# W_out's turns, the constant row and the value-output products placed between the first scores

## The diff under test

The prologue ends with the prep rounds and unit 0's last piece. W_out's transposes (two pieces of four), the constant row and the value-output products (four pieces of four heads) are put after score halves 1 to 6 of the first batch, in three PSUM banks of their own; the first step waits for all seven. The constant row is no longer added to x1 of unit 0 before its store; x1 is stored and the next x loaded in the prologue, and the row is added to x1 of batches 0 and 1 just before their projection. The vectors u and w16 are formed as two sums over the eight pairs (16 output rows, 128 columns of a weight moving), copied and turned by two transposes; before, each pair was a product with two moving columns. The tile `probs_half` is cleared later, since it now holds a weight and a replicated bias for longer.

```diff
@@ -119,7 +119,9 @@


 FIRST_ORDER = [("weight", r) for r in range(7)] + [("prep", r) for r in range(3)] + [("weight", 7)] + \
-    [("prep", r) for r in range(3, PREP)] + [("weight", r) for r in range(8, 15)]
+    [("prep", r) for r in range(3, PREP)]
+LATE = [("turn", 0), ("turn", 1), ("row", 0)] + [("value", n) for n in range(4)]
+LATE_AT = {1: LATE[0:2], 2: LATE[2:3], 3: LATE[3:4], 4: LATE[4:5], 5: LATE[5:6], 6: LATE[6:7]}


 def misc_plan():
...
@@ -485,7 +491,10 @@

 def store_x1(sp, w, u, x1_dram):

-    sp.wait_ge(w.x1_made, u + 1)
+    if u:
+        sp.wait_ge(w.x1_made, u)
+    else:
+        sp.wait_ge(w.normed, 2)
     sp.dma_start(x1_dram[2 * u:2 * u + 2].rearrange("b q d -> q b d"), w.xt[:, :, :]).then_inc(w.x_out, 16)


@@ -541,13 +550,15 @@
         self.wQ = probs_half[:, 0:8 * D].rearrange("p (a n) -> p a n", a=8)
...
-        self.bVrep = [part(2, 1024, 4, S), part(3, 1024, 4, S)]
-        self.wsq, self.wsk = part(4, 1024, D), part(4, 1024 + D, D)
-        self.wsT = part(4, 1024 + 2 * D, 2, D)
+        self.woT = [part(3, 1024, 4, D), part(4, 1024, 4, D)]
+        self.bVrep = [probs_half[:, 8 * D:8 * D + 4 * S].rearrange("p (a n) -> p a n", a=4), part(2, 1024, 4, S)]
+        self.wsq, self.wsk = part(1, 1024, D), part(1, 1024 + D, D)
+        self.wsT = part(1, 1024 + 2 * D, 2, D)
         self.brow = probs[5][0:24, 1024:1152]
         self.bcol = part(5, 1152, 3, 8)
-        self.bQ, self.bb, self.bK = part(5, 1176, 8, 2), part(5, 1192, 8, 2), part(5, 1504, 8, 2)
+        self.bQ, self.bK = part(0, 1024, 8, H + 2), part(0, 1024 + 8 * (H + 2), 8, H + 2)
+        self.bb = part(5, 1192, 8, 2)
+        self.turned = probs[1][0:H, 1024:1024 + 2 * D]
         self.ones = part(5, 1208, S)
         self.bo = probs[5][0:1, 1308:1308 + D]
...
@@ -603,6 +620,8 @@
     sp.wait_ge(w.n2_out, 32)
     load_rows(sp, n2, 0, n2hi_dram, n2lo_dram, 0, rows_in)
     sp.wait_ge(f.pad_out, 16)
+    store_x1(sp, w, 0, x1_dram)
+    load_x(sp, w, 1, x)
     turn_c(sp, w, 0, c_dram)


@@ -657,11 +676,10 @@
     unit_scalar(act, w, 0, 5, f.unit(5))


-def last_scalar(act, f, VO):
-
-    for n in range(4):
-        act.wait_ge(f.w_ready, f.R_VO + n + 1)
-        act.copy(VO[:, 4 * n:4 * n + 4, 0, :], f.bank(f.R_VO + n, a=4)).then_inc(f.w_hi, 1)
+def late_scalar(act, f, VO, n):
+
+    act.wait_ge(f.late_ready, LATE.index(("value", n)) + 1)
+    act.copy(VO[:, 4 * n:4 * n + 4, 0, :], f.late(("value", n), a=4)).then_inc(f.late_hi, 1)


 def first_vector(dve, f, w, A_hi, A_lo):
@@ -710,27 +728,28 @@

 def small_vector(dve, f, w, u):

+    dve.wait_ge(f.small_ready, 1)
+    dve.tensor_copy(f.turned, f.bank(f.R_SMALL, H, 2 * D))
+    dve.tensor_scalar(w.kc[:, :], f.bank(f.R_SMALL)[0:S, 2 * D:2 * D + H], 0.125, None, ALU.mult).then_inc(f.small_out, 1)
     dve.wait_ge(f.w_ready, f.R_SMALL + 1)
-    dve.tensor_scalar(u[:, :], f.bank(f.R_SMALL)[:, 0:H], 0.125, None, ALU.mult)
-    dve.tensor_copy(w.w16[:, :], f.bank(f.R_SMALL)[:, H:2 * H])
-    dve.tensor_scalar(w.kc[:, :], f.bank(f.R_SMALL)[0:S, 2 * H:3 * H], 0.125, None, ALU.mult).then_inc(f.w_done, 1)
+    dve.tensor_scalar(u[:, :], f.bank(f.R_SMALL)[:, 2 * D + H:2 * D + 2 * H], 0.125, None, ALU.mult)
+    dve.tensor_copy(w.w16[:, :], f.bank(f.R_SMALL)[:, 2 * D + 2 * H:2 * D + 3 * H]).then_inc(f.w_done, 1)
     unit_vector(dve, w, 0, "c", f.unit(6))


-def last_vector(dve, f, w, VO):
-
-    unit_vector(dve, w, 0, "set", f.unit(7))
-    for n in range(2):
-        dve.wait_ge(f.w_ready, f.R_WOT + n + 1)
-        dve.tensor_copy(f.woT[n], f.bank(f.R_WOT + n, a=4)).then_inc(f.w_done, 1)
-    for n in range(4):
-        dve.wait_ge(f.w_hi, 4 + n + 1)
-        dve.tensor_tensor(VO[:, 4 * n:4 * n + 4, 1, :], f.bank(f.R_VO + n, a=4),
-                          VO[:, 4 * n:4 * n + 4, 0, :].bitcast(F32), ALU.subtract).then_inc(f.w_done, 1)
-    dve.wait_ge(f.w_ready, f.R_CONST + 1)
-    dve.tensor_copy(w.const_row[:, :], f.bank(f.R_CONST, S, D)).then_inc(f.w_done, 1)
-    dve.wait_ge(f.w_done, f.R_CONST + 1)
-    unit_vector(dve, w, 0, "const", None)
+def late_vector(dve, f, w, VO, piece):
+
+    kind, n = piece
+    if kind == "value":
+        dve.wait_ge(f.late_hi, n + 1)
+        dve.tensor_tensor(VO[:, 4 * n:4 * n + 4, 1, :], f.late(piece, a=4),
+                          VO[:, 4 * n:4 * n + 4, 0, :].bitcast(F32), ALU.subtract).then_inc(f.late_done, 1)
+        return
+    dve.wait_ge(f.late_ready, LATE.index(piece) + 1)
+    if kind == "turn":
+        dve.tensor_copy(f.woT[n], f.late(piece, a=4)).then_inc(f.late_done, 1)
+    else:
+        dve.tensor_copy(w.const_row[:, :], f.late(piece, S, D)).then_inc(f.late_done, 1)
@@ -777,47 +796,55 @@
     turn(5)


-def small_tensor(pe, f, w, prep_read):
+def small_tensor(pe, f, w, ident, prep_read):

     bank_free(pe, f, prep_read, "weight", f.R_SMALL)
     pe.wait_ge(f.b_cleared, 4)
     pe.wait_ge(f.wQ_in, 16)
     pe.wait_ge(f.consts, 3)
+    both = f.bank(f.R_SMALL, H, 2 * D)
+    for n, (bias, weight) in enumerate(((f.bQ, f.wK), (f.bK, f.wQ))):
+        columns = bias.rearrange("r a n -> r (a n)")
+        for p in range(8):
+            pe.matmul(both[:, n * D:(n + 1) * D], columns[:, H * p:H * (p + 1)], weight[:, p, :],
+                      start=(p == 0), stop=(p == 7))
     small = f.bank(f.R_SMALL)
-    for p in range(8):
-        pe.matmul(small[:, 2 * p:2 * p + 2], f.wK[:, p, :], f.bQ[:, p, :], start=True, stop=True)
-        pe.matmul(small[:, H + 2 * p:H + 2 * p + 2], f.wQ[:, p, :], f.bK[:, p, :], start=True, stop=True)
-    pe.matmul(small[0:S, 2 * H:3 * H], f.ones, f.bb.rearrange("r p a -> r (p a)"), start=True, stop=True)\
-        .then_inc(f.w_ready, 1)
+    pe.matmul(small[0:S, 2 * D:2 * D + H], f.ones, f.bb.rearrange("r p a -> r (p a)"), start=True, stop=True)\
+        .then_inc(f.small_ready, 1)
+    pe.wait_ge(f.small_out, 1)
+    for n in range(2):
+        last = pe.transpose(small[:, 2 * D + (1 + n) * H:2 * D + (2 + n) * H], f.turned[:, n * D:(n + 1) * D], ident[0:H, 0:H])
+    last.then_inc(f.w_ready, 1)
     pe.wait_ge(f.w_done, f.R_SMALL + 1)
     unit_tensor(pe, w, 0, 6, f.unit(6))


-def last_tensor(pe, f, w, ident, prep_read):
-
-    unit_tensor(pe, w, 0, 7, f.unit(7))
-    pe.wait_ge(f.wo_in, 16)
-    for n in range(2):
-        bank_free(pe, f, prep_read, "weight", f.R_WOT + n)
+def late_tensor(pe, f, ident, piece):
+
+    kind, n = piece
+    at = LATE.index(piece)
+    if at >= 3:
+        pe.wait_ge(f.late_done, at - 2)
+    if piece == LATE[0]:
+        pe.wait_ge(f.wo_in, 16)
+        pe.wait_ge(f.wv_in, 16 * 5)
+    if kind == "turn":
         for i in range(4):
             p = 4 * n + i
-            last = pe.transpose(f.bank(f.R_WOT + n, a=4)[:, i, :], f.wo[:, p * 128:(p + 1) * 128], ident[:, :])
-        last.then_inc(f.w_ready, 1)
-    pe.wait_ge(f.wv_in, 16 * 5)
-    pe.wait_ge(f.w_done, f.R_WOT + 2)
-    for n in range(4):
-        bank_free(pe, f, prep_read, "weight", f.R_VO + n)
+            last = pe.transpose(f.late(piece, a=4)[:, i, :], f.wo[:, p * 128:(p + 1) * 128], ident[:, :])
+    elif kind == "row":
+        pe.wait_ge(f.late_done, 2)
+        pe.wait_ge(f.bias_made, 2)
+        for p in range(8):
+            pe.matmul(f.late(piece, S, D), f.bVrep[p // 4][:, p % 4, :], f.woT[p // 4][:, p % 4, :],
+                      start=(p == 0), stop=False)
+        last = pe.matmul(f.late(piece, S, D), f.ones[0:1, :], f.bo, start=False, stop=True)
+    else:
         for i in range(4):
             h = 4 * n + i
-            last = pe.matmul(f.bank(f.R_VO + n, a=4)[:, i, :], f.wVz[h // 8][:, h % 8, :],
+            last = pe.matmul(f.late(piece, a=4)[:, i, :], f.wVz[h // 8][:, h % 8, :],
                              f.woT[h // 8][:, h // 2 % 4, :], start=True, stop=True)
-        last.then_inc(f.w_ready, 1)
-    bank_free(pe, f, prep_read, "weight", f.R_CONST)
-    pe.wait_ge(f.bias_made, 2)
-    for p in range(8):
-        pe.matmul(f.bank(f.R_CONST, S, D), f.bVrep[p // 4][:, p % 4, :], f.woT[p // 4][:, p % 4, :],
-                  start=(p == 0), stop=False)
-    pe.matmul(f.bank(f.R_CONST, S, D), f.ones[0:1, :], f.bo, start=False, stop=True).then_inc(f.w_ready, 1)
+    last.then_inc(f.late_ready, 1)

@@ -956,9 +983,6 @@
                             load_mask(b, t)
                         if t == 2 and b == 0:
                             load_context(1)
-                            store_x1(sp, w, 0, x1_dram)
-                            load_x(sp, w, 1, x)
-                            load_x1(0, 0)
                         if t == 2 and 1 <= b <= CHUNKS // 2:
                             clear(2 * b - 2)
                         if t == 5 and turned_over is not None:
@@ -985,6 +1009,7 @@

                 first_sync(sp, f, w, x, wq_s, wk_s, wv_s, b_Q, b_K, b_V, W_Q, W_V, W_out, b_out, ctx_in, nat, nat_in, c_dram,
                            x1_dram, n2hi_dram, n2lo_dram, n2, rows_in)
+                load_x1(0, 0)
                 periods(sp, emit)
```

(75 more changed lines are left out.)

## What the kernel has to compute

```python
Q = (input_Q @ W_Q.T + b_Q).reshape(batch, -1, NUM_HEADS, D_K).transpose(0, 2, 1, 3)
K = (input_K @ W_K.T + b_K).reshape(batch, -1, NUM_HEADS, D_K).transpose(0, 2, 1, 3)
V = (input_V @ W_V.T + b_V).reshape(batch, -1, NUM_HEADS, D_V).transpose(0, 2, 1, 3)
scores = jnp.einsum('bhqd,bhkd->bhqk', Q, K) / np.sqrt(D_K).astype(np.float32)
scores = jnp.where(attn_mask[:, None, :, :], jnp.float32(-10000.0), scores)
attn = jax.nn.softmax(scores, axis=-1)
out = jnp.einsum('bhqk,bhkd->bhqd', attn, V)
out = out.transpose(0, 2, 1, 3).reshape(batch, -1, NUM_HEADS * D_V)
return out @ W_out.T + b_out
...
x = x + _L0_attn_ref(_layernorm(x, axis=-1), L0_attn_WQ, L0_attn_WK, L0_attn_WV)
x = x + _L0_xattn_ref(_layernorm(x, axis=-1), ctx_1024, ctx_1024, mask_BxSxS2_bk1, ...)
x = x + _L0_ffn_ref(_layernorm(x, axis=-1), ...)
```

## Where the time went without the edit

| what | value |
|---|---|
| time, median of 3 runs | 1536.94 us (1536.71 to 1537.18) |
| profiled execution: own time, span | 1538.34 us, 1536.6 us |
| busy share of the span: TensorE, VectorE, ScalarE, GpSimd | 94%, 74%, 57%, 64% |
| mean granted TensorE clock | 0.968 of full speed |
| TensorE busy and clock, 23 to 39 us | 15.57 of 16 us, 0.50 |
| TensorE busy and clock, 39 to 50 us | 10.17 of 11 us, 0.65 |
| TensorE busy and clock, 50 to 68 us | 13.52 of 18 us, 0.81 |
| VectorE and GpSimd busy, 50 to 68 us | 10.18 and 8.79 us |
| TensorE busy and clock, 68 to 100 us | 29.68 of 32 us, 1.00 |
| TensorE busy and clock, 100 to 200 us | 98.27 of 100 us, 1.00 |

### One profiled run, no edit

One profiled execution on the slowest core, in us unless ns is written; L12 is line 12 of the kernel. 1 busy time (PEld: TensorE's weight loads), 2 busy tenths in 40 slices (PEclk: granted clock), 3 DMA queues, 4 the chain that ended last, 5 costly groups with the idle time before them and its releaser, 6 DMA issues. The chain is left out here.

```text
span 1536.6 us, 29985 instructions
## 1 busy us (share of the span) xinstructions
PE 1440.5 (94%) x10530; PEld 1382.7 (90%) x10530; DVE 1133.4 (74%) x2771; ACT 881.9 (57%) x1663; POOL 989.5 (64%) x1127
## 2 busy tenths in 40 slices
PE   7899999999999999999999999999999999966796
PEld 6799999999999999999999999999999999955585
DVE  4587777777787878787877777777878686758565
ACT  2465666656565656565656656566656565616453
POOL 4575767666675757575757676766757675425564
PEclk7899999999999999999999999999999999967898
DMA  4211111111111111121111111111111101024322
GB/s 117 63 50 48 54 41 53 40 41 56 37 58 46 56 37 44 45 62 36 58 46 57 36 55 36 43 50 30 54 43 50 35 33 32 8 77 135 93 64 90
DMA packets 101022, 80.97 MB, mean 53 GB/s; under 512 B 16922, under 2 KB 99691, under 8 KB 100875
## 3 DMA queue, kind: packets, MB, share of 16 engines
q1 hardware_dynamic: 96138, 73.64, 16.2%
q0 software_dynamic: 2112, 4.29, 0.8%
q10 hardware_dynamic: 2624, 1.14, 0.3%
HBM read 67.89 MB, written 11.15 MB: 51 GB/s over the span
## 5 line engine op out<-in xcount | busy, mean ns | idle before, releaser
L1125 ACT CAST pT_hi<-banks 128x512 fp32r<-128x512 f32 (+1 forms) x672 | 362.5, 542 | 297.5 <-PE banks L1318 292.3
L1202 DVE TENSOR_TENSOR pT_lo<-banks,pT_hi 128x512 fp32r<-128x512 f32 (+1 forms) x576 | 360.3, 626 | 232.3 <-ACT pT_hi L1125 227.8
L1051 POOL TENSOR_SCALAR probs<-probs,row_inv 128x1408 f32<-128x1408 f32 x192 | 279.1, 1454 | 225.3 <-DVE row_inv L1194 225.1
L1318 PE MATMUL banks<-ident,probs 128*128 128x128 f32 (+1 forms) x2304 | 366.3, 274 | 19.0 <-DVE pT_lo L1202 9.5
L1028 POOL TENSOR_SCALAR bias<-mask,c_all 128x1444 f32<-128x1444 uint8 (+1 forms) x208 | 307.1, 1476 | 118.9 <-DVE nmax L1187 107.7
L1116 ACT ACTIVATE probs<-probs,nmax 128x1448 f32<-128x1448 f32 x192 | 289.8, 1509 | 78.8 <-DVE nmax L1187 78.5
L1342 PE MATMUL banks<-pT_hi,ctx_hi 128*128 128x256 f32 (+1 forms) x1056 | 325.5, 308 | 0.3 <-DVE ctxT_lo L1228 0.3
L1318 PEld LDWEIGHTS banks<-ident,probs 128*128 128x128 f32 (+1 forms) x2304 | 267.1, 139 | 40.9 <-DVE pT_lo L1202 25.9
L1342 PE MATMUL banks<-pT_hi,ctx_lo 128*128 128x256 f32 (+1 forms) x1056 | 301.4, 285 | 0.0
L1342 PE MATMUL banks<-pT_lo,ctx_hi 128*128 128x256 f32 (+1 forms) x1056 | 300.3, 284 | 0.0
L1302 PE MATMUL banks<-ctxT_hi,qh 128*128 128x362 f32 x832 | 240.1, 370 | 3.1 <-DVE nmax L1187 3.0
(11 more groups left out here) (291 smaller groups left out, 2319.7 us busy)
## 6 DMA issues: line engine op xcount, KB each, us to landing
mask<-in_mask_BxSxS_bk SPq DMA_DIRECT2D x192, 180.5 KB
nat<-in_ctx SPq DMA_DIRECT2D x16, 704.0 KB
up_raw<-in_L_ffn_W SPq DMA_DIRECT2D x32, 128.0 KB, 2.6
xs_dram<-empty SPq DMA_DIRECT2D x20, 130.0 KB, 1.7
rows<-xs_dram SPq DMA_DIRECT2D x10, 260.0 KB
down_raw<-in_L_ffn_W SPq DMA_DIRECT2D x16, 128.0 KB, 3.1
t_both<-yk_dram SPq DMA_DIRECT2D x3, 512.0 KB, 4.9
mask<-in_mask_BxSxS_bk SPq DMA_DIRECT2D x16, 90.2 KB
```

What stands on the lines that cost most here:

```text
L1051: pool.tensor_scalar(prob(j)[0:n, 0:FIRST], prob(j)[0:n, 0:FIRST], rinv[0:n, s:s + 1], 1.0, ALU.mult, ALU.mult)
L1125: act.copy(pT_hi[tslot(i, j)][:, 0:width], banks[:, T_BANK + j % 2, 0:width]).then_inc(turned_hi, 1)
L1202: dve.tensor_tensor(p_lo, turn, p_hi.bitcast(F32), ALU.subtract).then_inc(turned_lo, 1)
L1318: last = pe.transpose(banks[0:m, T_BANK + j % 2, at_col:at_col + 128], prob(t)[:, c0:c0 + m], ident[:, :])
```

## A guess before measuring

TensorE was taken to bound the kernel (94% busy over the span). A first score 7 us earlier, less 2 to 3 us given back, with bias products at zero, made about 4.5 us: 1532.4 us, range 1528.5 to 1537.2.

## Timing with the edit

Run time stayed within half a per cent, down by 0.35%.

The changed kernel takes 1533.74 us, the median of 8 runs (1528.47 to 1534.97), and the kernel before took 1538.10 us beside it. The recorded ratio is 0.9965, with a 95% interval of 0.995 to 0.9979: 5.4 us less, between 3.2 and 7.7 us. The two medians by themselves differ by 4.4 us. The profiled execution took 1532.47 us, its span is 1530.6 us, its mean granted clock 0.974.

A forecast was written before the change was run, and what follows sets the result against it.

The forecast's parts named there:

- The first score starts some 7 us earlier: Before the first score: 10.9 us leave TensorE's path, but GpSimd's last query splits end at 43.0 us; start about 7 us earlier.
- The second wait, for x, vanishes: Early load of x removes VectorE's 2.71 us statistics hold and the 2.95 us wait of TensorE's fourth score half behind it.
- 2 to 3 us are given back among the first scores: First score to first turned probabilities: eight halves and moved pieces need 18 to 21 us instead of 17.3, returning 2 to 3.
- The TensorE work: Among the first score halves: 11 us already needed, plus 7 to 8 us at full clock for value products, turns and constant row.
- its case for the other side: Clock stays half after the new wait, pieces run half rate, copies stall scores: 7 us and 1 more eaten, 1538 us; slower 0.06.
- The bias products count zero: Bias products in the prologue: new form about as long at half clock, transposes and copies add over 1 us; counted as zero.
- that case (if the clock rises meanwhile they save): New bias products: if the clock rises meanwhile, they save as much as the two transposes with copies add, over 1 us.
- What is gained in the first 68 us is carried to the end: After the first 68 us: TensorE, 98% busy between 100 and 200 us, carries an earlier start through to the end.

## Looking back

### Why the prediction was right, and which of its terms were off

The change made the kernel 5.4 us faster (3.2 to 7.7 us, ratio 0.9965; 4.4 us by the medians), and 4.5 us was forecast. The main cause is the move of W_out's transposes, the constant row and the value-output products from ahead of the first score to the places between the first scores. With that move alone, and the bias products as before, the kernel took 0.9962 of the time before (0.9946 to 0.9979), as much off as with the whole change. The early store and load of x belong to that move; no run separates them from it. Part of the gain in the traces goes with a granted clock that stayed up longer, and whether the move caused that is open.

**The first score starts some 7 us earlier: right.** The prediction read 10.9 us of TensorE work leaving the path, and a start held back to 43.0 us by GpSimd's query splits. With the move alone and the bias products at half clock as before, the first score started at 42.84 instead of 50.09 us, 7.25 us earlier (0.3 us of it lay already ahead of the bias products), and what released it was that split (a wait of 3.81 us for it). In the profiled execution of the whole change it started at 39.80 us; the other 3.0 us go with the clock, below.

**The second wait, for x, vanishes: right.** VectorE's statistics had waited 2.71 us for the load of x, and the fourth score half 2.95 us behind them. After the change neither waits.

**2 to 3 us are given back among the first scores: too small.** From the first score to the first turned probabilities it took 17.33 us before and 22.15 us after; 4.8 us were given back, and 4.9 us in the trace of the move alone with its bias products at half clock. The TensorE work was sized about right: the turns and the row occupy 1.56 and 2.27 us of the list and the four value pieces add about 0.9 us each, some 7.5 us, though the turns ran at half clock. Two things were missed. The prediction counted at full clock (half clock after the new wait was its case for the other side), but the clock stayed at half until about 45 us: the first two score halves took 3.76 us, and before the third half started 2.39 us after the first. How much of that reached the first step no run separates. The other is the end of the chain: the first turned probabilities waited 2.31 us for the copy of the last piece, which stood in VectorE's list behind a score half. With that copy taken one score half earlier, the wait was 0.52 us and the stretch 20.54 us, 1.6 us shorter.

**The bias products count zero: wrong for the sums put in alone, and not resolved on top of the move.** Put alone into the kernel before, the sums over pairs took 3.1 us off (ratio 0.998, 0.9966 to 0.9993); the first score started 2.5 us earlier, and the clock, at half from 21 us, was full again by 25 us. The prediction had named that case (if the clock rises meanwhile they save); whether the sums bring the rise is not shown. On top of the move they took nothing off that could be seen (0.9965 with them, 0.9962 without, intervals some 0.3% wide). The two parts taken alone, 3.1 and 5.8 us, come to more than the 5.4 us of both, but with intervals of 2 us and more to either side this does not show that they fail to add. At full clock the sums are the longer form, 5.17 us against 4.25 us up to the unit's product that needs them. And there the products are not what ends last: the first prep products behind them waited for the reload of the normalised rows, 0.72 us in the changed kernel and 1.58 us with the old products.

**What the prediction did not have: the clock of the prologue moves by itself.** It allowed for a clock that rises under the bias products, not for one that falls at another place in the next execution. Two executions of the kernel with the move alone had the fall near 26 us and near 21 us, and their first turned probabilities started at 61.93 and 65.08 us. Those 3.15 us are more than the 2 to 3 us that it let go back. The Trainium skill, "TensorE: Matmul & The Clock Gate", section "What's actually happening", says that the number of slow matmuls varies between runs of one kernel with the phase of the activity monitor at its start. These two executions agree that it varies (all 32 instructions of the two-column bias products at full clock in one, at half clock in the other); that the phase is the reason, no run here shows.

So the sum with the bias products at half clock in both kernels is 7.25 less 4.9, about 2.3 us at the first turned probabilities, and 3.1 us at the last projection of the attention. In the executions of the whole change and of the move alone where the clock fell late, 3 us more were gained there, 5.5 us in all. The measured 5.4 us is thus probably a mean over executions of either kind. The timed runs of the move alone fit that: three with a mean granted clock of 0.974 took 1527.0 to 1530.6 us, four with 0.970 took 1534.6 to 1536.4 us. But the mean does not say where the clock was low, and the kernel before spread too (0.967 to 0.971, 1534.9 to 1544.1 us). A single profile does not share the gain out exactly: the time from the last projection to the end of the span lay between 181.0 and 184.7 us in the seven traces, whatever the kernel. That the forecast total was near is luck in part: it rests on two misses that work against each other, a give-back taken 2 us too small and a late fall of the clock not foreseen. Whether the move makes a late fall likelier is open: it was late in three of four profiled executions with the moved work and in none of three without it, in one of which the clock came back at once.

**What is gained in the first 68 us is carried to the end: right.** From the first turned probabilities on nothing was given back: 5.5 us there became 6.3 us at the first projection of this kind (152.3 instead of 158.6 us), and it was still 6.3 us at the last (1347.6 instead of 1353.9 us). In the stretch from 100 to 200 us TensorE is busy 98% before and after.

### What to carry to other kernels

Work that is needed only later can be taken from ahead of the first tile and put between the first tiles, but count what holds the first tile back once it is gone, and follow the last moved piece to its last reader: its copy, at the end of another engine's list, can end later than all the matmuls (2.31 us here, mended to 0.52 us by one place in the list). And look at what else stands in the list of the engine that now holds the first tile back: GpSimd's last query splits came behind 1.47 us of mask bias, which no run moved. Two cuts in one prologue may not add: the sums took 3.1 us off alone and nothing that could be seen beside the move. Before crediting a change of a few us in a prologue to its form, look at the granted clock in both traces, and in a second execution of the same kernel.

### What the runs showed of the hardware

The granted clock fell to half at different places in executions of one program (near 26 and near 21 us), and the first turned probabilities started 3.15 us apart, of which 0.2 us lay ahead of the fall (TensorE's return from its wait at 20.26 and 20.46 us). In both, TensorE had been idle for 2.51 us up to that return (the wait for the normalised rows); in one the clock fell within a microsecond of its return, in the other after some 6 us of work with one gap of 0.43 us.

A float32 product (a pair of instructions) with 128 stationary and 2 moving columns costs as much as one with 16 stationary and 128 moving columns: 0.22 us at full clock for the first (0.43 us at half), and for the second 16 instructions of the sums over pairs start over 1.75 us, 0.22 us a pair, at full clock too. The Trainium skill, "TensorE: Matmul & The Clock Gate", section "LDWEIGHTS (loading the stationary operand)", says that the time of a weight load goes by the number of stationary columns, not by the rows. By its formula two loads of 128 columns take 107 ns each, an estimate of 0.21 us for the pair; the trace agrees with it at full clock (0.22 us; with the move alone weight loads were busy all of the 2 us from 23 us), and shows twice that at half (0.43 us).
